# First chunk of a selective scan prepared beside the end of a convolution, and four chunks' sums loaded during the last chunk

**Trace summary.** How to read it: one execution, slowest core, us unless ns; L and a number is a source line. 1 busy time by engine, 2 the same in 40 slices (tenths; PEclk the granted TensorE clock), 3 DMA queues, 4 the chain that set the end, 5 groups by cost and what they waited for, 6 DMA issues and landing times.

```text
span 2916.8 us, 43001 instructions; the slowest of 8 cores (2854.6 to 2916.8 us)
## 1 busy us (share of the span) xinstructions
PE 2282.0 (78%) x13462; PEld 1645.0 (56%) x13462; DVE 2605.7 (89%) x2482; ACT 2366.3 (81%) x3890; POOL 2306.6 (79%) x925
## 2 busy tenths in 40 slices
PE   5968788888888888888888888788786678871379
PEld 1726666666666666666666666566565534430279
DVE  5929999999999999999999999999999855999434
ACT  3449999999999999999999999999998744588322
POOL 2319999999999999999999999999999733301430
PEclk9989999999999999999999999999999977965589
DMA  3331111211111111111111111111111186446420
GB/s 88 109 104 48 45 59 41 63 56 48 59 52 52 59 43 56 49 59 52 57 50 59 41 59 48 49 59 48 48 48 37 55 218 166 141 173 244 146 74 11
DMA packets 86073, 216.55 MB, mean 74 GB/s; under 512 B 13964, under 2 KB 18966, under 8 KB 85239
## 3 DMA queue, kind: packets, MB, share of 16 engines
q1 hardware_dynamic: 80820, 200.36, 21.8%
q0 software_dynamic: 4224, 12.98, 1.6%
q10 hardware_dynamic: 804, 0.46, 0.1%
HBM read 137.04 MB, written 76.71 MB: 73 GB/s over the span
## 4 chain that ended last, share of the span: by engine, by line
ACT 13%; PE 11%; issue 9%; DVE 9%; POOL 9%; another core or an unknown queue 2%; DMA 2%; SPq 1%; DVEq 0%; ACTq 0%; POOLq 0%
POOL arena L736 8%; ACT bank L917 5%; ACT arena L927 4%; DVE arena L1187 3%; PE bank L1514 3%; PE bank L1664 3%; DVE arena L1275 2%; PE bank L1509 2%; ACT arena L1033 1%; PE bank L1630 1%; DMA arena<-yb_d 1%; DVE arena L1175 1%; PE bank L1649 1%; DVE arena L1254 1%
## 5 line engine op out<-in xcount | busy, mean ns | idle before, releaser
L1187 DVE TENSOR_TENSOR_SCAN arena<-bank,carry,arena 128x512 f32<-128x512 f32 x1728 | 2046.2, 1262 | 14.7 <-ACT bank L917 6.7
L736 POOL TENSOR_TENSOR arena<-arena 128x1536 f32<-128x1536 f32 x576 | 1969.9, 3461 | 0.0
L1514 PE MATMUL bank<-cst,arena 128*128 128x128 f32 x10512 | 1352.8, 278 | 359.1 <-DVE arena L1187 178.2
L1514 PEld LDWEIGHTS bank<-cst,arena 128*128 128x128 f32 x10512 | 1168.5, 142 | 774.3 <-DVE arena L1187 580.4
L917 ACT ACTIVATE bank<-arena,aneg 128x512 f32<-128x512 f32 x1728 | 1200.2, 695 | 109.4 <-DVE arena L1187 104.7
L927 ACT ACTIVATE arena<-bank,cct 128x384 f32<-128x384 f32 x1152 | 652.5, 566 | 6.7 <-PE bank L1514 5.7
L1509 PE MATMUL bank<-arena,cst 128*128 128x512 f32 x648 | 334.2, 599 | 4.8 <-ACT arena L899 4.8
L715 POOL TENSOR_TENSOR arena<-arena 128x1024 f32<-128x1024 f32 x54 | 128.4, 2377 | 60.2 <-DVE arena L1175 60.2
L1275 DVE TENSOR_TENSOR_SCAN arena<-arena 128x768 f32<-128x768 f32 x88 | 155.5, 1809 | 6.9 <-DMA h_d<-arena 2.8
L1630 PE MATMUL bank<-arena 96*128 96x384 f32 x288 | 129.8, 613 | 35.0 <-DVE arena L1258 33.1
L1033 ACT COPY arena<-arena 128x1536 f32<-128x1536 f32 x48 | 132.8, 2826 | 5.4 <-DVE arena L1275 5.2
(11 more groups left out here) (140 smaller groups left out, 1669.9 us busy)
## 6 DMA issues: line engine op xcount, KB each, us to landing
arena<-bc_d SPq DMA_DIRECT2D x144, 512.0 KB, 3.8
h_d<-arena SPq DMA_DIRECT2D x96, 384.0 KB, 2.4
arena<-u_d SPq DMA_DIRECT2D x36, 256.0 KB, 3.5
z_d<-arena SPq DMA_DIRECT2D x18, 256.0 KB, 2.1
u_d<-arena SPq DMA_DIRECT2D x4, 1152.0 KB, 6.6
arena<-u_d SPq DMA_DIRECT2D x36, 128.0 KB, 3.8
yf_d<-arena SPq DMA_DIRECT2D x18, 256.0 KB, 4.1
yb_d<-arena SPq DMA_DIRECT2D x18, 256.0 KB, 4.2
```

Of the source, the lines that this page charges most:

```text
L736: pool.tensor_tensor(dbu[:, g % DBU_RING, ks, :], du[:, c % 2, ks, :], b, ALU.mult).then_inc(dBu_ready, 1)
L1187: dve.tensor_tensor_scan(h[:, g % H_RING, k, :], DA[k % 2][:, :], dbu[:, g % DBU_RING, k, :], carry[:, n, k:k + 1], ALU.mult, ALU.add).the ...
L1514: return pe.matmul(to, of, ident, start=first, stop=True, is_transpose=True, skip_group_check=True)
```

**Old kernel.**

| what | value |
|---|---|
| median of 3 runs | 2917.52 us |
| profiled execution | 2918.61 us, span of its slowest core 2916.8 us |
| spans of the 8 cores | 2854.6 to 2916.8 us |
| VectorE busy | 2605.7 us (89%) |
| ScalarE busy | 2366.3 us (81%) |
| GpSimd busy | 2306.6 us (79%) |
| TensorE busy | 2282.0 us (78%) |

**Computes.**

```python
def layer0(x, ...):                      # x: (2, 96, 96, 96)
    xz = einsum('bchw,ce->bhwe', x, W_in) + b_in
    xx, z = split(xz, 2)                 # 192 channels each
    xc = silu(depthwise_conv3x3(xx, w_dw) + b_dw)
    flat = xc.reshape(b, 192, L)         # L = 9216
    flipped = xc[:, :, ::-1, ::-1].reshape(b, 192, L)
    xl = concatenate([flat, flat, flipped, flipped])       # 768 channels
    x_dbl = xl @ W_x                     # 6 of dt, 16 of B, 16 of C
    delta = softplus(dt_r @ W_delta + b_delta)
    # scan over the L positions, for 768 channels x 16 states
    h = exp(delta * A) * h + (delta * u) * B
    y = sum_n(h * C) + D * u
    yh = y1 + y2 + y3 + y4               # the flipped two turned back
    yn = layernorm(yh) * ln_g + ln_b
    return (yn * silu(z)) @ W_out

x = x + layer0(group_norm(x))
x = x + layer1(group_norm(x))            # four gated linear scans, not touched
```

**Patch.**

- In phase 0, VectorE makes its second set of taps half by half (the second half of the rows first), and the SiLU and store of its results are in three parts, at rows 5, 7 and 10.
- The first chunk's `u` is loaded at row 8, its `x_dbl` is made at row 10, and the turned C and the first two delta tiles at row 11.
- `barrier` is cut in two, `leave` and `enter`. TensorE, ScalarE and VectorE make the first chunk's softplus between the two. Each of its six delta tiles has a PSUM bank; VectorE makes two short operations of each item, where ScalarE made one of them and TensorE added a third part.
- The arena is laid out anew, so that these tiles don't lie over what the convolution uses. The input slots of phase 2 lie over `uu`, `ab`, `ee`, `ww` and `ll`.
- In the last chunk the sums of three chunks are loaded, and those of a fourth behind it, before the second barrier (before: of one chunk).

```diff
+PART_AT = {5: 0, 7: 1, 10: 2}
+FIRST_U_AT, XDBL_ROWS, DELTA_ROWS = 8, 10, 11
...
         def delta_bank(m, i):
-            return DA[1] if m == 0 and i % 2 else MIX
+            return (*DA, *Y, MIX)[i] if m == 0 else MIX
...
+            def store_part(part):
+                if part == 0:
+                    sp.wait_ge(sets_silu, 2)
...
+                    if r == FIRST_U_AT:
+                        sp.wait_ge(sets_stored, 48)
+                        for row in range(2):
+                            sp.wait_ge(u_stored[row], 16)
+                        load_u(0)
+                    if r == XDBL_ROWS:
+                        store_b(0)
...
+            spread_b(0, 0)
             load_u(1)
-            store_b(0)
...
+                    if p == 3 and c >= 1:
+                        store_y(c - 1)
+                    if c == NCH - 1 and p >= 5:
+                        load_sums(p - 5)
...
-            load_sums(0)
+            load_sums(IN_RING - 1)
             store_y(NCH - 1)
             barrier(sp, 1)
             def load_later_sums(c):
-                if c:
+                if c >= IN_RING:
                     load_sums(c)
...
+            for pair in range(PAIRS):
+                times_u(0, pair)
             for step in STEPS:
...
+                    if r2 * 2 + q == XDBL_ROWS:
+                        reverse_rest(0)
                     for c in z_with(r2 * 2 + q):
                         silu_z(c)
+                    if r2 * 2 + q == XDBL_ROWS:
+                        act.wait_ge(scan_ready, 1)
+                        copy_xdbl(0)
...
-            barrier(act, 0)
+                    if r2 * 2 + q == DELTA_ROWS - 1:
+                        copy_c(0)
+                    if r2 * 2 + q in PART_AT:
+                        silu_part(PART_AT[r2 * 2 + q])
+            leave(act)
...
+            def first_exp(i):
+                wait(act, first_part_added, 2 * (i - 2) + 1)
+                abs_of_delta(0, i)
+                wait(act, first_rest, i - 1)
+                exp_of_abs(0, i)
+            def first_log(i):
+                wait(act, first_part_added, 2 * (i - 1))
+                log_of_sum(0, i)
             act.preload_act_table_set("natural_log_exp_and_others")
-            act.wait_ge(carry_zeroed, 1)
+            for i in range(KT + 1):
+                if i < KT:
+                    first_exp(i)
+                if i:
+                    first_log(i - 1)
+            enter(act, 0)
...
+                else:
+                    for half in (1, 0):
+                        for tap in range(9):
+                            add_tap(1, tap, half, 18 + 9 * (1 - half) + tap)
...
+            def first_softplus(i):
+                dve.wait_ge(first_part_added, 2 * (i + 1))
+                dve.wait_ge(first_rest, i + 1)
+                dve.tensor_tensor(dt[:, 0, i, :], dt[:, 0, i, :], delta_bank(0, i)[:, :], ALU.add).then_inc(dt_ready, 1)
+            def first_corrections(i):
+                dve.wait_ge(exp_neg_done, i + 1)
+                wait(dve, ln_done, i - 1)
+                dve.tensor_scalar(ww[:, i % 2, :], ee[:, i % 2, :], -1.0, -1.0, ALU.mult, ALU.add).then_inc(one_plus_exp, 1)
+                dve.wait_ge(one_plus_exp, i + 1)
+                dve.scalar_tensor_tensor(dt[:, 0, i, :], ww[:, i % 2, :], 1.0, ee[:, i % 2, :], ALU.add, ALU.add) \
+                    .then_inc(first_rest, 1)
...
+                    if r == XDBL_ROWS:
+                        pe.wait_ge(scan_ready, 1)
+                        pe.wait_ge(projection_copied, 2 * XB)
+                        start_xdbl(0)
+                        add_to_xdbl(0)
+                        finish_xdbl(0)
+                    if r == DELTA_ROWS:
+                        turn_c(0)
                     for c in z_with(r):
                         project_z(c)
+                    if r == DELTA_ROWS:
+                        for i in range(2):
+                            delta(0, i)
...
+            leave(pe)
+            def first_add(i):
+                pe.wait_ge(abs_done, i + 1)
+                pe.matmul(delta_bank(0, i)[:, :], ident, ab[:, i % 2, :], start=False, stop=True, skip_group_check=True) \
+                    .then_inc(first_part_added, 1)
+                pe.wait_ge(ln_done, i + 1)
+                pe.matmul(delta_bank(0, i)[:, :], ident, ll[:, i % 2, :], start=False, stop=True, skip_group_check=True) \
+                    .then_inc(first_part_added, 1)
+            for i in range(2, KT):
+                delta(0, i)
+            for i in range(KT):
+                first_add(i)
+            enter(pe, 0)
```

More of the change, by code:

```diff
@@ L50 @@
 Z_EARLY = 3
-SET_AT = {NR // 2 - 5: 0, NR // 2 - 2: 1}
+PART_AT = {5: 0, 7: 1, 10: 2}
+FIRST_U_AT, XDBL_ROWS, DELTA_ROWS = 8, 10, 11
 T = 512
@@ L104 @@
 K_END = K_ONE + 1
-ARENA = 48000
+ARENA = 48384
 IMAGE_PIECES = 6
@@ L234, in vmamba_then_s6 @@
         ab, ee, ww, ll = (v.rearrange("p (q t) -> p q t", q=2) for v in (ab, ee, ww, ll))
-        uu = uu.rearrange("p (q j t) -> p q j t", q=2, j=4)
+        uu = [v.rearrange("p (j t) -> p j t", j=4) for v in (uu, uu_odd)]
         ys = ys.rearrange("p (k t) -> p k t", k=PAIRS)
@@ L335, in vmamba_then_s6 @@
         A_exped = sem("A_exped")
-        carry_zeroed = sem("carry_zeroed")
+        first_part_added = sem("first_part_added")
+        first_rest = sem("first_rest")
+        scan_ready = sem("scan_ready")
         u_in = [sem(f"u_in_{q}") for q in range(2)]
@@ L417, in vmamba_then_s6, with leave, enter @@
         out_stored = sem("out_stored")
+        def leave(eng):
+            eng.drain().then_inc(phase_done, 1)
+        def enter(eng, index):
+            eng.wait_ge(phase_done, ENGINES * (index + 1))
         def barrier(eng, index):
-            eng.drain().then_inc(phase_done, 1)
-            eng.wait_ge(phase_done, ENGINES * (index + 1))
+            leave(eng)
+            enter(eng, index)
         def wait(eng, semaphore, count):
@@ L434, in piece @@
             for m in (step // N + 1, (step + LEAD) // N + 1):
-                if 0 <= m < NCH and step - (m - 1) * N in table:
+                if 1 <= m < NCH and step - (m - 1) * N in table:
                     return m, table[step - (m - 1) * N]
@@ L493, in in_slot @@
         def in_slot(c):
-            return IN_RING - 1 - c % IN_RING
+            return c % IN_RING
         def turns(stages):
@@ L543, in store_set, with load_u, store_b @@
                 else:
[L544 to L548, removed]
+                    sp.wait_ge(sets_silu, 2 + part)
+                    half = 2 - part
+                    rows = slice(half * HH // 2, (half + 1) * HH // 2)
+                    sp.dma_start(u_d[0:128, (HH + half * HH // 2) * W:(HH + (half + 1) * HH // 2) * W],
+                                 p_ac[:, 1, rows, :].rearrange("p h w -> p (h w)")).then_inc(sets_stored, 16)
+            def load_u(m):
+                wait(sp, du_ready, KT * (m - 1))
+                wait(sp, xdbl_psum, m - 1)
+                wait(sp, d_added, 2 * (m - 1))
+                u, fwd, bwd = uu[m % 2], bass.ds(m * T, T), bass.ds(L - T - m * T, T)
+                for to, of in ((u[:, 0, :], u_d[0:128, fwd]), (u[0:64, 1, :], u_d[128:D, fwd]),
+                               (u[:, 2, :], u_d[0:128, bwd]), (u[64:128, 3, :], u_d[128:D, bwd])):
+                    sp.dma_start(to, of).then_inc(u_in[m % 2], 16)
+            def store_b(m):
+                sp.wait_ge(xdbl_copied, m + 1)
+                sp.dma_start(bc_d[m % 2], xd[B0:B0 + N, :]).then_inc(B_stored, 16)
             for c in range(Z_EARLY):
@@ L568, in _ @@
             barrier(sp, 0)
[L570 to L583, removed]
             def store_y(c):
@@ L611, in store_merge_part, with load_sums @@
                 sp.dma_start(mf_d[:, (2 * d + ct) * 2 * LAT:(2 * d + ct + 1) * 2 * LAT], f_out).then_inc(merge_weight_stored, 16)
-            load_u(0)
+            def load_sums(c):
+                at, q = bass.ds(post[c] * T, T), in_slot(c)
+                wait(sp, post_turned, 2 * (c - IN_RING + 1))
+                if c == 0:
+                    sp.wait_ge(dt_ready, KT * NCH)
+                    sp.wait_ge(y_stored, 64 * (NCH - 1))
+                    sp.wait_ge(d_added, 2 * (NCH - 1))
+                    sp.wait_ge(du_ready, KT * (NCH - 1))
+                    sp.wait_ge(xdbl_psum, NCH - 1)
+                if post[c] in (0, NCH - 1):
+                    sp.wait_ge(y_stored, 64 * NCH)
+                back = bass.ds(L - T - post[c] * T, T)
+                for i, (of, where) in enumerate(((yf_d, at), (yb_d, back))):
+                    sp.dma_start(o_in[:, q, i, 0, :], of[0:128, where]).then_inc(post_in[q], 16)
+                    sp.dma_start(o_in[0:64, q, i, 1, :], of[128:D, where]).then_inc(post_in[q], 16)
+            spread_b(0, 0)
             load_u(1)
-            store_b(0)
             sp.dma_start(f_yw[:, :, :], yw.rearrange("(k p) m -> p k m", p=128)).then_inc(yw_in, 16)
@@ L627, in _ @@
```

(107 more changed lines are left out.)

44 lines of the change are left out of this document (15 added, 29 removed).

**Outcome.** New time over old: 0.9886, so faster.

The changed kernel took 2880.47 us (median of 4 runs, 2876.19 to 2883.18) against 2914.45 us before (4 runs, 2905.22 to 2918.73). The ratio is 0.9886, with a 95% interval of 0.9870 to 0.9903: faster by 28 to 38 us.

The account below looks back on a forecast made before the run. The prediction took chains of waits to bound the kernel at both barriers, with no engine full. Savings of 26 us at the first and 7 us at the second made 33 us, so 2884 us, between 2868 and 2900.

Parts of the forecast that it names:

- Both places bound by waits, the scan untouched: At both barriers a chain of waits binds, no engine full; the scan between, bound by VectorE and GpSimd, runs as before.
- The convolution ends 5 us later: Convolution before the first barrier: x_dbl, two deltas and ScalarE's wait at row 7 move its last SiLU to near 165 us.
- A softplus item at 2.1 us instead of 4.66: First barrier: six banks let items overlap, leaving three VectorE operations of 0.69 us each, 2.1 us an item.
- terms of 13 and 4 us: First barrier: 13 us for six softplus items plus 4 us to fill the chain; last item near 184 us.
- Gain at the first barrier 26 us: First scan starts near 190 us instead of 216.19 us, saving about 26 us, all on the path.
- Gain at the second barrier 7 us: Second barrier: with four chunks' sums present, the 7.21 us wait for the second's load goes; 7 us counted.
- The way to the slower side: Rows 8 to 11: u's load holds SyncE's queue, convolution ends 30 us later, about 2922 us; no separate chance given.

**Why the prediction was right, and which of its terms were off.**

The main cause of the outcome is the first barrier. The first chunk of the scan is prepared earlier and its six softplus items overlap, so the first scan starts at 192.7 us instead of 213.7 us (mean of the 8 cores), and nothing behind it gives this back. The early loads of the sums add 8 us. The kernel went from 2914.45 us to 2880.47 us. The forecast was 2884 us, with a range of 2868 to 2900 us, and a gain of 33 us as 26 + 7.

- Both places bound by waits, the scan untouched: right. The scan took 2114.7 us before and 2113.6 us after. VectorE's busy time stayed (2605.7 and 2612.6 us).
- The convolution ends 5 us later: the term that was mis-sized. It ended 9.4 us later, at 169.0 us. With the preparation put back behind the convolution it still ended 4.9 us later, good to about 1 us. So about half of the cost is the new order of taps, SiLU and stores, of which the forecast had only counted a wait of ScalarE at row 7. That order brings row 9's input late: TensorE waits 3.3 us for it on every core, and its granted clock is 0.69 to 0.83 from 140 to 150 us (1.00 before). The other 4.5 us are x_dbl, the turned C and two deltas among TensorE's rows.
- A softplus item at 2.1 us instead of 4.66: near, and in part by luck. It took 2.27 us, with VectorE as its limit, as forecast. But the forecast took three operations of 0.69 us, where one of them took 0.43 us, and it had no wait beside GpSimd, which lengthened two operations to 2.73 us; items without one followed each other in 1.72 us. From the start of the last SiLU to the first scan the forecast had 25 us (165 to 190), and the slowest core has 24.2 us (168.22 to 192.41). The forecast's terms of 13 and 4 us lead from 165 to 182 us and not to the 184 us that it wrote for the last item; it names nothing for the other 2 us. The trace has 1.4 us from the convolution's end to the first item, in which ScalarE loads its activation table.
- Gain at the first barrier 26 us: it was 21.0 us on the mean of the cores. The first scan came at 192.7 us and not at 190, by the convolution's larger delay (its last SiLU started at 168.4 us on the mean of the cores and not at 165). The other 2.5 us are one of reading: the forecast counted from the 216.19 us of the slowest core, and the mean was 213.7 us.
- Gain at the second barrier 7 us: 8.0 us in the trace, 8.4 us with the four loads alone in the kernel before, and 10.9 us lost with them taken out of the changed kernel. The reason given, that the 7.21 us wait for the second chunk's sums goes, holds: with one chunk's sums early, the wait came back with 8.51 us.
- The way to the slower side, large stores that hold SyncE's queue and stall the rows: half of its mechanism is there. ScalarE waits 9.7 us at row 7 for a store of z behind 2.3 MB of stores. But their place on SyncE's queue is not the cause. With the large stores issued by ScalarE the wait was 9.66 us and the convolution ended at 169.1 us; the DMA engines were 88 to 89% busy in both kernels. The stall did not grow to 30 us: it ended before row 8, and x_dbl waited for the load of u for at most 1.4 us (4.2 us on one core of the second profiled execution, which had no 3.3 us wait at row 9). The 2922 us given for this case need 30 us on top of the 5 already counted.
- The sum came out within 4 us of the measured time although a term missed by 4.4 us. That closeness is in part chance. On the mean of the cores the gain is 28.4 us, and the changed kernel, timed once more, had a ratio of 0.9903, some 28 us. The first timing gave 34 us. The 33 us forecast lie in the interval of the first timing, 28 to 38 us, but the parts measured in the traces add up to its lower end.

What the forecast didn't see is that each half of the first part gives little alone. With the overlap alone (preparation behind the convolution) the first scan started at 207.4 us, with the placement alone (two banks instead of six) at 207.6 us. Each is 6 us sooner than before, and together they are 21.0 us sooner. Of the 8.6 us that the two gains are short of it, some 4 to 5 us are the cost of the new order, which only the placement needs: each of the two kernels pays it, and the full change pays it once. The rest, some 4 us, was not traced to its end. It fits the items with two banks, which ran one behind the other at 5.0 us instead of the 4.66 us of before, and on two cores at 6.9 us with TensorE at 0.53 and 0.57 of its clock.

**What to carry to other kernels.**

Where a pipeline starts behind a barrier, its first item pays the whole latency that all later ones hide: count what stands between the barrier and the first item of the bound engine, and put it beside the phase before. A chain that passes several engines overlaps only as far as its buffers reach. With two PSUM banks for six tiles, and ScalarE's instructions left in the order made for six, it stayed serial at 5.0 us a tile; with six banks it ran at 2.3 us. Price the host phase too: work put among its rows, and the reordering that makes its inputs ready, lengthened it by 9.4 us here, almost a third of the 30.4 us that the gap behind it lost (54.1 to 23.7 us).

**What the runs showed of the hardware that was not expected.**

In the softplus of the changed kernel VectorE's last-but-one operation of an item, with two inputs in SBUF, took 0.69 us four times and 2.73 us twice, from 177.13 and from 182.49 us on the slowest core. Timeline of GpSimd on the same core:

```profile
176.93 2.39 POOL L746 TENSOR_TENSOR arena<-arena 128x1024 f32<-128x1024 f32 x1 [27.44 <-DVE arena L1235]
182.26 2.40 POOL L746 TENSOR_TENSOR arena<-arena 128x1024 f32<-128x1024 f32 x1 [2.95 <-DVE arena L1235]
```

Each long one begins 0.2 us after a GpSimd operation and ends 0.5 us after it (179.86 against 179.32, 185.22 against 184.66). It is the same on all 8 cores. In the kernel with two banks for the six delta tiles no such operation met one of GpSimd, and all took 0.69 us. The Trainium skill, "SBUF — State Buffer", section "Who interferes with whom", has a VectorE instruction with two SBUF inputs contend with a GpSimd instruction that reads SBUF, over ports that are an exclusive lock, and has the order of issue decide which of them is blocked; the trace agrees. The two cost 4.1 us of VectorE's time in the last 16 us before the scan. How much of it reaches the first scan was not tried.

The granted clock of TensorE differed between cores of one execution over the same instructions: in the kernel with two banks it was 0.90 on core 7 and 0.53 on core 4 from 173 to 206 us, with items of 5.02 and 6.92 us, and the first scan at 206.6 and 212.6 us.
